# Dense edge counts built from aligned pairs of edge columns instead of single columns

## The edit

Columns are visited in aligned pairs: a block's range is now counted in pairs (edge number shifted by 8 and not by 7), and each visit makes two `hot_key` matrices in two instructions, and both `hot_lo` matrices in one instruction of another operation. TensorE does four products a visit. The ring has two slots of two columns, in the same space. A block whose range begins or ends in the middle of a pair now also takes the other column of that pair, in which it finds none of its edges. GpSimd's wait for a landing of the preceding group (`landed[q * GC - 3]`) is in the kernel before as well, and the diff leaves it as it is.

```diff
--- before.py
+++ after.py
@@ -34,7 +34,8 @@
 SUB = 16
 PARTS = [7] + [6] * 7
 PART_RING = 4
-HOT_RING = 4
+HOT_RING = 2
+HOT_COLS = 2
 
 
 CONVS, PASSES = 4, 6
@@ -187,9 +188,11 @@
         edge_in = ring_part(2 * COLS, COLS)
         key_lane = ring_part(3 * COLS, KEYS // 2).bitcast(F16)
         HOT_AT = 3 * COLS + KEYS // 2
-        hot_key = ring_part(HOT_AT, HOT_RING * KEYS // 2).bitcast(BF16).rearrange("p (u n) -> p u n", u=HOT_RING)
-        hot_lo = ring_part(HOT_AT + HOT_RING * KEYS // 2, HOT_RING * P // 2).bitcast(BF16).rearrange("p (u n) -> p u n", u=HOT_RING)
-        SUB_AT = HOT_AT + HOT_RING * (KEYS + P) // 2
+        HOTS = HOT_RING * HOT_COLS
+        hot_key = ring_part(HOT_AT, HOTS * KEYS // 2).bitcast(BF16).rearrange("p (u h n) -> p u h n", u=HOT_RING, h=HOT_COLS)
+        hot_lo = ring_part(HOT_AT + HOTS * KEYS // 2, HOTS * P // 2).bitcast(BF16).rearrange("p (u h n) -> p u h n", u=HOT_RING, h=HOT_COLS)
+        SUB_AT = HOT_AT + HOTS * (KEYS + P) // 2
+        assert COLS % HOT_COLS == 0
         sub_base = ring_part(SUB_AT, N_SUBS)
         sub_edge, sub_col, sub_diff, sub_sweep = (ring_part(SUB_AT + (i + 1) * (N_SUBS + 1) - 1, N_SUBS + 1)[0:1, :] for i in range(4))
         sub_i, sub_g = (ring_part(SUB_AT + (i + 5) * (N_SUBS + 1) - 1, N_SUBS + 1)[0:1, :].bitcast(I32) for i in range(2))
@@ -704,7 +707,7 @@
             ready(n.next())
             vec.tensor_copy(sub_i[:, :], sub_edge[:, :]).then_inc(prep, 1)
             ready(n.next())
-            vec.tensor_scalar(sub_g[:, :], sub_i[:, :], P.bit_length() - 1, None, ALU.arith_shift_right).then_inc(prep, 1)
+            vec.tensor_scalar(sub_g[:, :], sub_i[:, :], (P * HOT_COLS).bit_length() - 1, None, ALU.arith_shift_right).then_inc(prep, 1)
             ready(n.next())
             vec.tensor_copy(sub_col[:, :], sub_g[:, :]).then_inc(prep, 1)
             ready(n.next())
@@ -722,14 +725,17 @@
             with vec.Fori(0, N_SUBS) as s:
                 first, last, back = sub_range(DVE, s)
                 with vec.Fori(first, last + 1) as c:
-                    col = nc.s_assert_within(c - back, 0, COLS - 1,
-                                             skip_runtime_bounds_check_because="the ranges end with the sweep's last column")
+                    col = nc.s_assert_within((c - back) * HOT_COLS, 0, COLS - HOT_COLS,
+                                             skip_runtime_bounds_check_because="the ranges end with the sweep's last columns")
                     u = bass.ds(sub_visit(s, c) & (HOT_RING - 1), 1)
-                    vec.wait_ge(hot_used, sub_visit(s, c) + 1)
-                    vec.tensor_scalar(hot_key[:, u, :].rearrange("p a n -> p (a n)"), key_lane[:, :], edge_key[:, bass.ds(col, 1)], None,
-                                      ALU.is_equal)
-                    vec.tensor_scalar(hot_lo[:, u, :].rearrange("p a n -> p (a n)"), lane_bf[:, :], sub_base[:, bass.ds(s, 1)],
-                                      edge_lo[:, bass.ds(col, 1)], ALU.add, ALU.is_equal).then_inc(hot_ready, 1)
+                    for h in range(HOT_COLS):
+                        vec.wait_ge(hot_used, sub_visit(s, c) * HOT_COLS + h + 1)
+                        vec.tensor_scalar(hot_key[:, u, h, :].rearrange("p a n -> p (a n)"), key_lane[:, :], edge_key[:, bass.ds(col + h, 1)], None,
+                                          ALU.is_equal)
+                    vec.scalar_tensor_tensor(out=hot_lo[:, u, :, :].rearrange("p a h n -> p (a h) n"),
+                                             in0=lane_bf[:, :].unsqueeze(1).broadcast_to([P, HOT_COLS, P]), scalar=sub_base[:, bass.ds(s, 1)],
+                                             in1=edge_lo[:, bass.ds(col, HOT_COLS)].unsqueeze(2).broadcast_to([P, HOT_COLS, P]),
+                                             op0=ALU.add, op1=ALU.is_equal).then_inc(hot_ready, 1)
 
             vec.wait_ge(weights_loaded, 16 * N_WEIGHTS)
             for l in range(2):
@@ -1418,7 +1424,7 @@
             pool.memset(range_f[:, :, :], 0.0)
             pool.iota(key_lane[:, :], [[1, KEYS]], base=0, channel_multiplier=0, **exact)
             pool.iota(sub_base[:, :], [[P, N_SUBS]], base=0, channel_multiplier=0, **exact)
-            pool.iota(sub_sweep[:, :], [[COLS - 1, N_SUBS + 1]], base=0, channel_multiplier=0, **exact)
+            pool.iota(sub_sweep[:, :], [[COLS // HOT_COLS - 1, N_SUBS + 1]], base=0, channel_multiplier=0, **exact)
             pool.iota(sub_lane[:, :], [[SUB, SUBS]], base=0, channel_multiplier=0, **exact)
             pool.drain().then_inc(consts_ready, 1)
 
@@ -1784,7 +1790,7 @@
             pe.sem_inc(mask_ready, 2)
             pe.sem_inc(groups_freed, RG)
             pe.sem_inc(sums_read, 2)
-            pe.sem_inc(hot_used, HOT_RING)
+            pe.sem_inc(hot_used, HOT_RING * HOT_COLS)
             pe.sem_inc(sub_copied, 2)
             pe.sem_inc(parts_used, PART_RING)
             pe.wait_ge(consts_ready, 2)
@@ -1830,9 +1836,10 @@
                     with pe.Fori(first, last + 1) as c:
                         u = bass.ds(sub_visit(s, c) & (HOT_RING - 1), 1)
                         pe.wait_ge(hot_ready, sub_visit(s, c) + 1)
-                        lo = hot_lo[:, u, :].rearrange("p a n -> p (a n)")
-                        pe.matmul(to[0], lo, hot_key[:, u, 0:KEY_CUT].rearrange("p a n -> p (a n)"), start=False, stop=False)
-                        pe.matmul(to[1], lo, hot_key[:, u, KEY_CUT:KEYS].rearrange("p a n -> p (a n)"), start=False, stop=False).then_inc(hot_used, 1)
+                        for h in range(HOT_COLS):
+                            lo = hot_lo[:, u, h, :].rearrange("p a n -> p (a n)")
+                            pe.matmul(to[0], lo, hot_key[:, u, h, 0:KEY_CUT].rearrange("p a n -> p (a n)"), start=False, stop=False)
+                            pe.matmul(to[1], lo, hot_key[:, u, h, KEY_CUT:KEYS].rearrange("p a n -> p (a n)"), start=False, stop=False).then_inc(hot_used, 1)
                     for bank in to:
                         ins = pe.matmul(bank, zeros_bf[:, :], key_lane[:, 0:bank.shape[1]], start=False, stop=True)
                     ins.then_inc(sub_summed, 1)
```

## What the kernel has to compute

```python
# setup_inputs
src = jax.random.randint(..., (100000,), 0, 6250, jnp.int32)
dst = jnp.minimum((6250 * jax.random.uniform(..., (100000,)) ** 2.0).astype(jnp.int32), 99999)
_o = jnp.argsort(dst, stable=True)
...
# reference, one convolution (four of them)
def _gcn_conv(x, W, b, src, dst, norm, n_nodes):
    h = x @ W
    msg = h[src] * norm[:, None]
    out = jax.ops.segment_sum(msg, dst, num_segments=n_nodes)
    return out + b
...
# reference, one attention layer (two of them)
att = jnp.einsum('ehd,ehd->eh', q[dst], k[src]) / scale
ex = jnp.exp(att - m[dst])
s = jax.ops.segment_sum(ex, dst, num_segments=n)
alpha = ex / (s[dst] + 1e-16)
aggr = jax.ops.segment_sum((v[src] * alpha[:, :, None]).reshape(-1, D), dst, num_segments=n)
```

## Baseline

| what | value |
|---|---|
| median of three runs | 6456.07 us (6450.26 to 6472.11) |
| profiled execution, its own time | 6460.35 us |
| span of its profile | 6458.5 us |
| chain of waits, whole span | PE 34%, DVE 22%, issue 17%, POOL 9%, DVEq 9%, DMA 7% |
| chain of waits, 501 to 505 us (inside the counts) | issue 38.5%, DVEq L729 26.5%, DVEq L724 11.1%, DVE ring L729 9.2%, DVE ring L731 9.1%, DVEq L731 6.9% |
| table load of the block's range, L488, on DVE's sequencer | x80, median 948 ns |

### One profiled run, no edit

The page is one execution under the profiler, slowest core; times in us unless marked ns, Lnnn a source line. Parts: engine busy times, 40 slices in busy tenths (PEclk is TensorE's granted clock), DMA queues, the critical chain, the costliest instruction groups (busy, mean ns, idle before and its releaser), DMA issues.

```text
span 6458.5 us, 115492 instructions
## 1 busy us (share of the span) xinstructions
PE 4566.2 (71%) x24739; PEld 3558.1 (55%) x24740; DVE 3844.3 (60%) x10619; ACT 677.1 (10%) x1598; POOL 3396.8 (53%) x3512
## 2 busy tenths in 40 slices
PE   2577766667889799987677666666677666666665
PEld 1122155556767677776556444555666545555565
DVE  8644447774444534444355566766677567767676
ACT  0001100000000000000001100111122200111111
POOL 0000067664765567554777667765444367755452
PEclk9955588777999999998789798888888888887787
DMA  1001143323444344433333244543333244433332
GB/s 51 20 40 62 77 140 101 106 88 101 143 138 133 109 148 141 129 113 122 96 108 121 78 135 137 144 121 111 102 104 101 83 136 137 141 116 109 103 106 60
DMA packets 308327, 696.19 MB, mean 108 GB/s; under 512 B 68879, under 2 KB 118156, under 8 KB 306822
## 3 DMA queue, kind: packets, MB, share of 16 engines
q0 software_dynamic: 146944, 381.90, 21.0%
q10 hardware_dynamic: 94620, 196.31, 8.8%
q1 hardware_dynamic: 66538, 115.35, 5.9%
HBM read 625.45 MB, written 67.83 MB: 107 GB/s over the span
## 4 chain that ended last, share of the span: by engine, by line
PE 34%; DVE 22%; issue 17%; POOL 9%; DVEq 9%; DMA 7%; SPq 0%; POOLq 0%; ACT 0%; ACTq 0%
POOL ring L1449 9%; PE acc_ps L1969 8%; DMA ring<-rows,idx_stage 6%; PE bank L1949 5%; PE acc_ps L1873 4%; PE q_ps L1864 2%; PE bank L2011 2%; DVE dots L1027 2%; DVE wide L1024 2%; DVE even_rows L601 2%; PE bank L1934 2%; DVE msg L1044 2%; PE bank L2123 1%; PE bank L2151 1%; DVEq L729 1%
## 5 line engine op out<-in xcount | busy, mean ns | idle before, releaser
L1449 POOL DMA_INDIRECT ring<-rows,idx_stage x3360 | 3352.8, 998 | 1901.6 <-issue 944.2
L1969 PE MATMUL acc_ps<-ring,masks 128*128 x4800 | 1006.3, 359 | 333.4 <-DVE masks L807 165.7
L807 DVE SCALAR_TENSOR_TENSOR masks<-dst_f,neg_first,lane 128x256 f32<-128x256 f32 x1200 | 545.1, 484 | 1043.3 <-PE acc_ps L1969 901.3
L1969 PEld LDWEIGHTS acc_ps<-ring,masks 128*128 128x128 f32 x4800 | 820.3, 213 | 469.1 <-issue 406.2
L1873 PE MATMUL acc_ps<-msg,masks 128*128 x3904 | 694.9, 332 | 468.1 <-DVE msg L1044 466.8
L1873 PEld LDWEIGHTS acc_ps<-msg,masks 128*128 128x128 f32 x3904 | 612.0, 231 | 564.0 <-issue 560.0
L1864 PE MATMUL q_ps<-odd_rows,conv_only 128*128 (+1 forms) x3904 | 616.7, 313 | 397.7 <-DVE conv_only L814 390.2
L1864 PEld LDWEIGHTS q_ps<-odd_rows,conv_only 128*128 128x128 f32 x3904 | 549.6, 220 | 448.2 <-issue 440.1
L1434 POOL COPY idx_stage<-src_idx 128x28 int32 (+1 forms) x126 | 37.8, 300 | 1068.9 <-DVE bias_part L746 808.9
L814 DVE TENSOR_SCALAR conv_only<-conv_only,node_id 128x512 f32 x488 | 236.4, 497 | 348.2 <-PE q_ps L1864 216.5
L835 DVE SCALAR_TENSOR_TENSOR masks<-dst_f,neg_first,lane 128x512 f32<-128x512 f32 x488 | 366.4, 751 | 109.5 <-PE acc_ps L1873 87.9
(11 more groups left out here) (304 smaller groups left out, 6197.4 us busy)
## 6 DMA issues: line engine op xcount, KB each, us to landing
conv_only<-dst_rows SPq DMA_DIRECT2D x396, 256.0 KB, 3.4
ring<-rows,idx_stage POOLq DMA_INDIRECT x3360, 3.0
adjacency<-odd_rows ACTq DMA_DIRECT2D x10, 3136.0 KB, 8.9
conv_only<-adjacency ACTq DMA_DIRECT2D x70, 384.0 KB, 3.9
msg<-adjacency ACTq DMA_DIRECT2D x60, 384.0 KB
wide<-adjacency ACTq DMA_DIRECT2D x60, 384.0 KB, 3.6
turn_b<-adjacency ACTq DMA_DIRECT2D x60, 384.0 KB, 4.4
part<-adjacency ACTq DMA_DIRECT2D x30, 448.0 KB
```

What stands on the lines that cost most here:

```text
L807: return vec.scalar_tensor_tensor(out=to, in0=dst_f[:, bass.ds(col + 2 * h, 2)].unsqueeze(2).broadcast_to([P, 2, P]), scalar=neg_first[:, ...
L1449: pool.indirect_dma_start(ring[:, j, 0:WIDTH[p]], None, tables[p][:, :], bass.IndirectOffsetOnAxis(ap=idx_stage[:, half, j:j + 1], axis=0) ...
L1969: ins = pe.matmul(to, masks[:, u, j, :], rhs, start=False, stop=final and j == GC - 1)
```

## Timing with the edit

Faster: a run takes 1.8% less time than it did.

| what | before | after |
|---|---|---|
| median | 6465.57 us (8 runs, 6450.26 to 6472.11) | 6343.30 us (8 runs, 6336.54 to 6358.53) |
| ratio, 95% interval | | 0.9816 [0.9804, 0.9827], 1.8% faster |
| span of the profile | 6458.5 us | 6341.1 us |
| end of ScalarE's last copy of the counts | 816.6 us | 701.0 us |
| from there to the end | 5641.9 us | 5640.1 us |

The account below looks back on a forecast made before the run. The prediction took VectorE's sequencer to bound the counts: 469 us of visits become 419, 50 less, with 8 us taken off for late TensorE, so 6456 - 42 = 6414 us, range 6382 to 6456 us.

Parts of the forecast that it names:

- The limit: In building the counts, 598 us, VectorE's sequencer sets the pace: VectorE works 282 us only, a visit takes 1.08 us.
- The counts of work: In the counts, 434 visits become 257, with 80 more hot_key operations and 160 more products; everything behind only begins earlier.
- hot_lo's longer operation is hidden: In each visit of the counts, the 0.75 us of loop hides hot_lo's 484 ns on 256 elements.
- the length of a visit: In the counts, a visit of two columns should take 1.63 us, so 257 visits take 419 us, 50 less.
- 0.08 us for longer addresses: In each visit of the counts, the longer addresses add some 0.08 us to the 1.63 us.
- The 8 us for visits in which TensorE is late: In the counts, TensorE's four products come close to a visit's length; 8 us taken off the gain for late visits.
- The way to the other side: In the counts, TensorE limits at 1.00 us a column: 514 us, 45 more, time 6501 us; chance of slower 0.08.
- The prediction's other figure: In the counts, TensorE's four products a visit take about 1.3 us at the lower clock, close to the visit's 1.63 us.

## Looking back

### Why the prediction was wrong

The prediction was 6414 us, with 6382 to 6456 us as the range, a gain of 42 us. The kernel after took 6343.3 us, a gain of 122 us. That is below the range: the direction was right and the size was not.

The main cause is shown. VectorE's sequencer set the pace of the counts: its register and loop work for one visit took 1.08 us, with half the products or a longer `hot_lo` as well. Pairs cut the visits from 434 to 257, and a visit of two columns took 1.36 us, not twice 1.08. That is 469 us down to 350 us, and 119 of the 122 us gained.

- **The limit: right.** The prediction said that VectorE's sequencer bounds the counts, although the trace names TensorE before two thirds of the visits (287 of 434). With one of the two products left out of the old kernel the time was 6464.2 us against 6462.5 us. With one more register-valued wait a visit it was 59 us slower.
- **The counts of work: right.** It forecast 257 visits, 514 `hot_key` operations and nothing moved behind the stage. The trace has 257 and 514, and from the end of the counts the kernel takes 5640 us after and 5642 us before.
- **hot_lo's longer operation is hidden: right.** With that operation put alone into the old kernel, 478 ns for 308 ns, the time was 6455.2 us, ratio 0.9993 [0.9981, 1.0005].
- **The step that failed: the length of a visit.** The sum had 0.42 us for the first `hot_key`, 0.38 us until `hot_lo` is issued, 0.75 us of loop and 0.08 us for longer addresses, together 1.63 us. Measured were 0.34, 0.34 and 0.69 us: 1.37 us in the trace, median 1.36. The difference of 0.27 us, 257 times, is 69 us. The sum laid lengths of VectorE's operations and work of its sequencer end to end, and the two run side by side. In the kernel before the sequencer is at the addresses of `hot_lo` 0.02 us after `hot_key` has started, while that still runs, and from there it needs 1.06 us to the next `hot_key`. In the kernel after it is there after 0.29 us, and then needs 1.08 us. So the second column costs 0.27 us, and the prediction had in effect charged 0.55 us for it. A kernel of the same pairs with one `hot_key` a visit took 1.09 us a visit, which is the same 0.27 us less. The 0.08 us for longer addresses had no row behind it; the traces leave about 0.02 us for it. The rows of the kernel before gave a warning: the prediction read 0.73 us of operations and 0.44 us of idle time in a visit of 1.08 us, which is 1.17 us, because 0.42 us is the recorded length of a `hot_key` and the next operation starts 0.34 us after it.
- **The 8 us for visits in which TensorE is late: wrong.** No visit within a block took more than 1.63 us, and all 177 together were 1 us above their median. That 8 us and the 69 us above, on top of the forecast 42 us, give 119 us.
- **The way to the other side: its price was wrong.** The prediction named as its strongest rival that TensorE becomes the limit at 1.00 us a column, 514 us for the stage. But that was TensorE's pace for a visit and not for two products. Where TensorE had to catch up in the kernel before, it took 0.89 to 0.93 us a visit at the lower granted clock (33 visits) and 0.96 us at the full one (one visit). With four products a visit and four slots, so that it always had work, it took 1.11 us at the full clock and 1.28 to 1.31 us at the lower one. Both are under VectorE's 1.36 us. The prediction's other figure, about 1.3 us for four products at the lower clock, was the right one, and it did not fit the 1.00 us a column.

The gain has two parts. With pairs but `hot_lo` in its two old instructions the kernel took 6388.9 us: 74 us are from the pairs. The other 46 us are from making both `hot_lo` in one instruction.

The Trainium skill, page "Perfetto Trace Analysis", section "DVE / Act Engine Instruction", says that the recorded time of a VectorE instruction runs from its start in the ALUs until its writes are acknowledged, and that the sequencer is free once it has pushed it into the wait queue. The traces here agree that the sequencer is free: its work for `hot_lo` begins 0.02 us behind the start of a `hot_key` whose record is 0.42 us long. The next operation starts 0.08 us before that record ends, which fits the rest, though no run here shows what the end of a record stands for.

### What to carry to other kernels

In a loop with bounds in registers, take the distance between the starts of two rounds, and ask how it would change if the engine's operations were longer. If it would not, the round is sequencer work, and the cure is more work a round and fewer instructions, even at the price of work for nothing (80 of 514 columns here). Price an added operation by the sequencer's work for it, here 0.27 us for a second `hot_key`. The distance of two starts (0.34 us) was too high, and the recorded length (0.42 us) higher still. Then look at the next limit, which was close here: TensorE needed 1.11 us for a visit of four products. Idle time that is named after another engine in some rounds and after "issue" in others, at the same length, is not a wait for that engine.

### What the runs showed of the hardware

- An added wait whose number is worked out in registers cost 0.15 us a round on VectorE's sequencer: 0.05 us in a longer register instruction, 0.04 us in a new one and 0.05 us of issue. The loop's own branch has a record of 56 ns in the kernel before:

```profile
L724 DVEq COMPARE_BRANCH  x434: 50/56/80, 219.4 to 814.2; - x145
```

The Trainium skill, page "Advanced Engine Details and Errata", section "Control Flow Timing", has about 108 ns for a compare-and-branch. The record is half of that. From its start to the sequencer's next record it was 0.19 us in the 354 rounds that went back, and 0.08 us in the 80 that ended the loop (medians). The page's figure lies between the two, and no run here isolates the branch.

- The granted clock did not follow the number of products. From 300 to 600 us it was 0.57 in the kernel before with two products a visit of 1.08 us and 0.62 in the one with the longer `hot_lo`, which does the same on TensorE, 0.53 with two in a visit of 1.23 us, 1.00 with one product a visit, 0.93 in the kernel after, and 0.95 and 0.96 in the two with one `hot_key` for four products, which do the most products in the same time. Each is one profile, and what decides it stays open. With one product left out it nearly doubled, and the time stayed.
- From `hot_lo`'s start to the next `hot_key` it was 0.75 us with one `hot_key` a visit and 0.69 us with two. The sequencer's share from `hot_lo`'s addresses on stayed at 1.08 us in both; `hot_lo` itself starts about 0.07 us later against it, since it stands behind two operations of 0.34 us while the sequencer needs 0.27 us for one.
